# Opening of a fused attention and tree feed-forward kernel: where weight row sums, block 0's products and the W_in load are done

### What is the reference?

```python
def attn(x, Wq, bq, Wk, bk, Wv, bv):            # x: (2, 4096, 512)
    q, k, v = [unit(x @ W.T + b) for W, b in ((Wq, bq), (Wk, bk), (Wv, bv))]
    # unit(a) = ifft(fft(a) / (abs(fft(a)) + 1e-8)).real
    s = cumsum(ifft(fft(k) * fft(v)).real, axis=1)
    return ifft(fft(s) * conj(fft(q))).real

def ffn(x, W_in, b_in, W_out):                  # 8 trees of 255 nodes, depth 7
    logits = x @ W_in.T + b_in
    # each tree walks from its root, right where the logit is over 0;
    # dmap is 1 on the nodes of that path
    return (silu(logits) * dmap) @ W_out.T

x = x + attn(layernorm(x), ...)
x = x + ffn(layernorm(x), ...)
```

### What was edited?

The step with i = -1 and the opening become one list per engine, `first()`. The largest row entries of all weights (`tensor_reduce` on VectorE, and 16 passes on ScalarE for W_out) give way to sums of absolute values on ScalarE's accumulator: one pass each for W_q, W_k, W_v, four for W_in, four for W_out. W_in is queued behind the projection weights instead of behind block 0's transposes. All folds and the peak of W_in stand ahead of the projections on TensorE's list. For block 0 the products of k with v and of the sum with q go from GpSimd to VectorE, and the Nyquist row (`sp_`) goes from VectorE to GpSimd. In step 0 both remaining low parts of W_out stand right after the split of `xn2`, and the reciprocals stand between the trees. The loop from step 1 on is as before.

```diff
-        scan_out = take(J * D)
-        xn2 = scan_out.rearrange("p (j d) -> p j d", j=J)
+        xn2 = take(J * D).rearrange("p (j d) -> p j d", j=J)
+        abs_s = arena[:, spot[0] - 2 * J * D:spot[0]]
...
-        dft_s = win_mem[:, 6144:7168].rearrange("p (k f) -> p k f", k=2)
+        dft_s = win_mem[:, 7168:8192].rearrange("p (k f) -> p k f", k=2)
...
-            for j in range(J):
-                sp.wait_ge(xn1_lo_ready, j + 1)
-                transpose(j, xt, xt_ready)
-            sp.dma_start(win_s.rearrange("p (k w) -> p k w", k=KT),
-                         w_in_t.rearrange("(k p) w -> p k w", p=P)).then_inc(win_in, 16)
-            sp.dma_start(ident[:, :], eye).then_inc(win_in, 16)
-            sp.dma_start(wout_s.rearrange("p (m d) -> p m d", d=D), w_out_v).then_inc(wout_in, 16)
...
+            def first():
+                sp.dma_start(win_s.rearrange("p (k w) -> p k w", k=KT),
+                             w_in_t.rearrange("(k p) w -> p k w", p=P)).then_inc(win_in, 16)
+                sp.dma_start(ident[:, :], eye).then_inc(win_in, 16)
+                sp.wait_ge(x_loaded, 16)
+                sp.dma_start(xr, xa).then_inc(xr_ready, 16)
+                for j in range(J):
+                    sp.wait_ge(xn1_lo_ready, j + 1)
+                    transpose(j, xt, xt_ready)
+                sp.wait_ge(ln1_done, J)
+                sp.wait_ge(xr_ready, 16)
+                sp.dma_start(xa, x_v[1]).then_inc(x_loaded, 16)
+                sp.dma_start(wout_s.rearrange("p (m d) -> p m d", d=D), w_out_v).then_inc(wout_in, 16)
...
+                for j in range(J):
+                    sp.wait_ge(proj_full, 6)
+                    sp.wait_ge(xn1_lo_ready, J + j + 1)
+                    transpose(j, xt, xt_ready)
 
...
-+            def first():
+                pe.wait_ge(cleared, 1)
+                bias_fold()
+                fold_tile(Q, 0)
+                bound_of(Q)
+                fold_tile(Q, 1)
+                fold_tile(Q, 2)
+                bound_of(K)
+                fold_tile(Q, 3)
+                bound_of(V)
+                for m in range(KT):
+                    fold_tile(K, m)
+                for m in range(3):
+                    fold_tile(V, m)
+                pe.wait_ge(win_in, 16 * 3)
+                peaks_in_row(G_IN)
+                fold_tile(V, 3)
+                peak_to_all(G_IN)
+                pe.wait_ge(xt_ready, 16 * J)
+                project(0, Q)
+                project(0, K)
+                project(0, V)
+                peaks_in_row(G_OUT)
+                peak_to_all(G_OUT)
+                pe.wait_ge(const_in, 16 * N_CONST)
+                pe.wait_ge(z_hi_ready, 2)
+                pe.wait_ge(z_lo_ready, 1)
+                pe.wait_ge(sp_z_lo_ready, 1)
+                for j in range(J):
+                    inverse_transform(j)
...
+            def abs_rows(src, width, column, pieces):
+                if pieces:
+                    act.wait_ge(rows_summed, pieces)
+                act.activation(abs_s[:, 0:width], src, ACT.Abs, accum_out=column).then_inc(rows_summed, 1)
+            def projection_rows(q):
+                act.wait_ge(proj_in[q], 16)
+                abs_rows(wnat_s[:, q].rearrange("p k d -> p (k d)"), KT * D, mx[:, q, 0:1], q)
+            def win_rows(c):
+                act.wait_ge(win_in, 16 * 3)
+                abs_rows(chunks(win_s)[c], WIDTH, mx[:, G_IN, c:c + 1], 3 + c)
+            def wout_rows(c):
                 act.wait_ge(wout_in, 16)
+                abs_rows(chunks(wout_s)[c], WIDTH, mx[:, G_OUT, c:c + 1], 3 + PIECES + c)
...
+            def first():
+                act.wait_ge(cleared, 2)
+                act.activation(root_warm[:, :], ln_eps[:, :], ACT.Sqrt)
+                projection_rows(Q)
+                projection_rows(K)
+                std(0, mv1, rs1, ln1_mv, ln1_std)
+                fold_high(0)
+                projection_rows(V)
+                high(0, xn1, ln1_done, xn1_hi_ready)
+                for m in range(1, KT):
+                    fold_high(m)
+                for c in range(PIECES):
+                    win_rows(c)
+                    fold_high(KT + c)
+                for m in range(KT):
+                    fold_high(2 * KT + m)
+                act.wait_ge(consts_done, 1)
+                std(1, mv1, rs1, ln1_mv, ln1_std)
+                win_high(0)
+                evac_re(0, Q)
+                evac_im(0, Q)
+                square(0, Q)
+                win_high(1)
+                root(0, Q)
+                evac_re(0, K)
+                evac_im(0, K)
+                square(0, K)
+                win_high(2)
+                root(0, K)
+                win_high(3)
+                evac_re(0, V)
+                evac_im(0, V)
+                square(0, V)
+                act.activation(sp_den[:, :], sp_raw[:, :], ACT.Abs).then_inc(sp_abs_ready, 1)
+                act.wait_ge(xt_ready, 16 * J)
+                root(0, V)
+                for c in range(PIECES):
+                    wout_rows(c)
+                high(1, xn1, ln1_done, xn1_hi_ready)
+                act.wait_ge(z_sum, 1)
+                act.activation(z_hi[:, 0:2, :], prod[:, 0], ACT.Copy).then_inc(z_hi_ready, 1)
+                act.activation(z_hi[:, 2:4, :], prod[:, 2], ACT.Copy).then_inc(z_hi_ready, 1)
+                wout_high(0)
+                wout_high(1)
...
+            def first():
...
+                sum_squares(0, Q)
+                add_eps(0, Q)
+                q_unit(0)
+                sum_squares(0, K)
+                add_eps(0, K)
+                sum_squares(0, V)
+                pool.wait_ge(ss_ready, 3)
+                pool.wait_ge(sp_inv_ready, 1)
+                for q in (Q, K, V):
+                    p = slice(32 * q, 32 * q + 1)
+                    ins = pool.tensor_tensor(sp_hat[0:1, q, :], sp_raw[p, :], sp_den[p, :], ALU.mult)
+                ins.then_inc(sp_hat_ready, 1)
+                pool.wait_ge(sp_hat_ready, 1)
+                pool.tensor_tensor(sp_kv[:, :], sp_hat[:, K, :], sp_hat[:, V, :], ALU.mult).then_inc(sp_kv_ready, 1)
+                pool.wait_ge(sp_cum_ready, 1)
+                pool.tensor_tensor(sp_z[:, :], sp_cum[:, :], sp_hat[:, Q, :], ALU.mult).then_inc(sp_z_ready, 1)
+                pool.wait_ge(sp_z_ready, 1)
+                pool.tensor_scalar(sp_z_hi[:, :], sp_z[:, :], 1.0, None, ALU.mult).then_inc(sp_z_hi_ready, 1)
+                pool.wait_ge(sp_z_hi_ready, 1)
+                pool.tensor_tensor(sp_z_lo[:, :], sp_z[:, :], sp_z_hi[:, :], ALU.subtract).then_inc(sp_z_lo_ready, 1)
...
+            def first_bind():
+                dve.wait_ge(k_hat_ready, 1)
+                kr, ki, vr, vi = raw[:, K, 0:2], raw[:, K, 2:4], raw[:, V, 0:2], raw[:, V, 2:4]
+                dve.tensor_tensor(prod[:, 0], kr, vr, ALU.mult)
+                dve.tensor_tensor(prod[:, 1], ki, vi, ALU.mult)
+                dve.tensor_tensor(prod[:, 2], kr, vi, ALU.mult)
+                dve.tensor_tensor(prod[:, 3], ki, vr, ALU.mult).then_inc(bound, 1)
+            def first_unbind():
+                dve.wait_ge(cum_ready, 1)
+                dve.wait_ge(q_hat_ready, 1)
+                qr, qi, sr, si = raw[:, Q, 0:2], raw[:, Q, 2:4], cum[:, 0:2], cum[:, 2:4]
+                dve.tensor_tensor(prod[:, 0], sr, qr, ALU.mult)
+                dve.tensor_tensor(prod[:, 1], si, qi, ALU.mult)
+                dve.tensor_tensor(prod[:, 2], si, qr, ALU.mult)
+                dve.tensor_tensor(prod[:, 3], sr, qi, ALU.mult).then_inc(z_prod, 1)
+                dve.wait_ge(z_prod, 1)
+                dve.tensor_tensor(prod[:, 0], prod[:, 0], prod[:, 1], ALU.add)
+                dve.tensor_tensor(prod[:, 2], prod[:, 2], prod[:, 3], ALU.subtract).then_inc(z_sum, 1)
+            def first_z_low():
+                dve.wait_ge(z_hi_ready, 2)
+                dve.tensor_tensor(z_lo[:, 0:2], prod[:, 0], z_hi[:, 0:2], ALU.subtract)
+                dve.tensor_tensor(z_lo[:, 2:4], prod[:, 2], z_hi[:, 2:4], ALU.subtract).then_inc(z_lo_ready, 1)
+            def first():
+                dve.wait_ge(dft_in, 16 * 2)
+                for q in (Q, K, V):
+                    dve.tensor_reduce(mx[:, q, 1:KT + 1], b_nat[:, :, q:q + 1], AX_X, ALU.max, apply_absolute_value=True)
+                dve.tensor_tensor(b_pair[:, :, 0, :], b_nat[:, 0:2, :], b_nat[:, 2:4, :], ALU.add)
+                dve.tensor_tensor(b_pair[:, :, 1, :], b_nat[:, 0:2, :], b_nat[:, 2:4, :],
+                                  ALU.subtract).then_inc(b_pair_ready, 1)
+                even_rows(Q)
+                dve.tensor_tensor(w_odd[:, Q], wnat_s[:, Q, 0:2], wnat_s[:, Q, 2:4],
+                                  ALU.subtract).then_inc(odd_rows_ready[Q], 1)
+                dve.wait_ge(x_loaded, 16)
+                stats(0, xa, st1, mv1, ln1_stat, ln1_mv)
+                scale_group(Q)
+                normalise(0, xa, xn1, mv1, rs1, ln1_std, ln1_rstd, ln1_done)
+                fold_low(0)
```

(231 more changed lines are left out.)

250 lines of the change are left out of this document (67 added, 183 removed).

### What does the profiler show before the change?

One profiled execution on the slowest core, in us unless ns is written; L12 is line 12 of the kernel. 1 busy time (PEld: TensorE's weight loads), 2 busy tenths in 40 slices (PEclk: granted clock), 3 DMA queues, 4 the chain that ended last, 5 costly groups with the idle time before them and its releaser, 6 DMA issues.

```text
span 2076.2 us, 40944 instructions
## 1 busy us (share of the span) xinstructions
PE 2001.7 (96%) x15384; PEld 1484.2 (71%) x15384; DVE 1729.0 (83%) x2802; ACT 1051.0 (51%) x1941; POOL 794.2 (38%) x620
## 2 busy tenths in 40 slices
PE   8189999999999999999999999999999999999988
PEld 6177777777777777777777777777777777777755
DVE  6878888888898888888888889888888888888883
ACT  2565445564544555444556544455554445554442
POOL 1524344333434434343443343343334344343330
PEclk9689999999999999999999999999999999999999
DMA  7012111111110111111111111111111101111100
GB/s 272 20 31 52 51 31 34 47 40 51 51 51 20 40 51 40 51 51 40 30 40 41 50 51 51 30 30 51 40 51 51 48 23 40 49 42 51 41 11 21
DMA packets 163324, 96.74 MB, mean 47 GB/s; under 512 B 137954, under 2 KB 138466, under 8 KB 162786
## 3 DMA queue, kind: packets, MB, share of 16 engines
q1 hardware_dynamic: 163298, 96.40, 17.1%
HBM read 29.26 MB, written 16.78 MB: 22 GB/s over the span
## 4 chain that ended last, share of the span: by engine, by line
PE 93%; DVE 0%; issue 0%; ACT 0%; POOL 0%; DMA 0%; SPq 0%; DVEq 0%; ACTq 0%; POOLq 0%
PE bank_a L443 55%; PE bank_b L503 16%; PE bank_c L503 16%; PE bank_c L443 3%; PE bank_b L487 3%; DMA arena<-xn_pair 0%; POOL arena L793 0%; ACT wout_mem L651 0%; DVE st L842 0%; POOL arena L788 0%; SPq L308 0%; DVE arena L855 0%; DVE arena L987 0%; DVE arena L995 0%; DVE xn_pair L862 0%
## 5 line engine op out<-in xcount | busy, mean ns | idle before, releaser
L443 PE MATMUL bank_a<-arena,win_mem 128*128 128x256 f16 x6144 | 711.2, 273 | 13.0 <-DMA arena<-xn_pair 13.0
L443 PEld LDWEIGHTS bank_a<-arena,win_mem 128*128 128x128 f16 x6144 | 603.0, 98 | 84.7 <-DMA arena<-xn_pair 13.2
L443 PE MATMUL bank_a<-arena,wf_hi 128*128 128x256 f16 x3072 | 505.8, 273 | 1.7 <-ACT arena L606 1.7
L443 PE MATMUL bank_a<-arena,wf_lo 128*128 128x256 f16 x1536 | 419.0, 273 | 0.0
L638 ACT ACTIVATE arena<-bank_a,bias_in,s_logit 128x256 f32<-128x256 f32 x512 | 257.6, 561 | 212.3 <-DVE dec L947 211.2
L503 PE MATMUL bank_c<-wout_mem,arena 128*128 128x512 f16 x1536 | 342.0, 379 | 0.0
L503 PE MATMUL bank_b<-wout_mem,arena 128*128 128x512 f16 x1536 | 336.7, 379 | 0.0
L788 POOL TENSOR_TENSOR arena<-arena 128x512 f32<-128x512 f32 x96 | 125.2, 1304 | 545.7 <-ACT arena L626 545.6
L443 PEld LDWEIGHTS bank_a<-arena,wf_hi 128*128 128x128 f16 x3072 | 299.4, 98 | 36.6 <-ACT arena L606 2.0
L503 PEld LDWEIGHTS bank_b<-wout_mem,arena 128*128 128x128 f16 x1536 | 150.3, 98 | 181.2
L503 PEld LDWEIGHTS bank_c<-wout_mem,arena 128*128 128x128 f16 x1536 | 150.3, 98 | 167.6
(11 more groups left out here) (148 smaller groups left out, 2741.7 us busy)
## 6 DMA issues: line engine op xcount, KB each, us to landing
arena<-in_x SPq DMA_DIRECT2D x32, 512.0 KB, 3.4
arena<-arena SPq DMA_DIRECT2D x32, 512.0 KB, 2.9
out<-arena SPq DMA_DIRECT2D x64, 256.0 KB, 2.0
wout_mem<-in_w_in_t SPq DMA_DIRECT2D x1, 4096.0 KB, 12.6
arena<-in_w_out_t SPq DMA_DIRECT2D x1, 4096.0 KB, 24.1
arena<-xn_pair SPq DMA_TRANSPOSE x128, 3.2
win_mem<-in_wq SPq DMA_DIRECT2D x1, 1024.0 KB, 8.2
win_mem<-in_wk SPq DMA_DIRECT2D x1, 1024.0 KB, 11.2
```

What stands on the lines that cost most here:

```text
L443: mm = pe.matmul(bank, a, b, start=(n == 0), stop=(n == len(pairs) - 1))
```

### How long did it take before?

| what | value |
|---|---|
| median of 3 runs | 2080.25 us (2077.61 to 2081.31) |
| profiled execution, its own time | 2077.97 us |
| span of its profile | 2076.2 us |
| mean granted TensorE clock | 0.984 |
| TensorE busy | 2001.7 us (96%) |
| VectorE busy | 1729.0 us (83%) |
| ScalarE busy | 1051.0 us (51%) |
| GpSimd busy | 794.2 us (38%) |

### What was predicted before the run?

The prediction took TensorE to bound the loop, leaving only the opening to gain: 9 us from an earlier inverse transform plus 4 us net from the first decision's wait, 13 us in all, so 2067.0 us, range 2060.0 to 2075.0.

### What happened to the run time?

The edit hardly moved the run time (-0.45%).

| | median, us | ratio to before, 95% interval |
|---|---|---|
| before, beside it | 2077.91 | |
| after | 2069.11 (2068.46 to 2070.72) | 0.9955 [0.9944, 0.9966] |

The kernel got 8.8 us faster; 13 were forecast. Beside the later runs the kernel before took 2079.70 and 2078.37 us; its executions lie between 2076.5 and 2082.6 us, so a microsecond or two between medians means little. The profiled span went from 2076.2 to 2067.2 us. VectorE's busy time fell from 1729.0 to 1710.6 us, GpSimd's from 794.2 to 778.3, ScalarE's rose from 1051.0 to 1060.2.

A forecast was written before the change was run, and what follows sets the result against it.

The forecast's parts named there:

- TensorE bounds the loop, so only the opening counts: Whole kernel: TensorE hardly waits in the loop, so time moves only before block 0's feed-forward stage runs freely.
- W_in is loaded by 29 us, its scale comes near 49, and the projections start 3 us later at no cost: Opening: W_in, queued behind W_v, lands by about 29 us; scale 10 us earlier, near 49; projections' 3 us delay costs nothing.
- From the scale to the transform it takes 45 us again: Opening, W_in's scale to block 0's inverse transform: VectorE's 40 us of work plus 5 us waiting on ScalarE, again 45.
- the gain up to the transform: Opening, the 41.6 us wait: block 0's inverse transform starts near 95 us instead of 103.9, 9 us gained.
- The 6.3 us wait for the first decision: Step 0: one low part and both reciprocals (3.3 us) leave; wait nearly goes, reciprocals give back about 2; net 4 us.

### Why was the prediction right, and short by a third?

The main cause of the gain: the scale of W_in is there at 47.6 us instead of 58.8, and block 0's products run on VectorE, so the inverse transform of block 0 starts at 96.8 us instead of 103.9. With W_in queued late again the scale and the transform both came 7.8 us later and the kernel took 2079.4 us, as much as the kernel before (ratio 0.9998, 0.9988 to 1.0008). With the products back on GpSimd the transform started 6.1 us later and the kernel took 2076.2 us, which keeps less than half of the gain (ratio 0.9982, against 0.9955 with the whole change). By the traces the start of the transform adds up so: 11.2 us from the earlier scale, 5.7 from the moved products, and 9.9 lost in the stretch between them, to waits that the new lists bring in. That leaves 7.0.

- **TensorE bounds the loop, so only the opening counts.** Right. The transform starts 7.0 us earlier, block 1's residual 9.3 us earlier (170.85 us, before 180.11), and the span is 9.0 us shorter.
- **W_in is loaded by 29 us, its scale comes near 49, and the projections start 3 us later at no cost.** Right: ScalarE began on W_in at 26.9 us, the scale was there at 47.6, and the projections started at 45.7 us instead of 43.8. What makes it early is the place of the row passes in the lists, together with the load. The early load in the kernel before gained nothing (ratio 1.0004), since VectorE reached the rows only at 47.4 us all the same. With the early load kept and W_in's row passes back on VectorE between the fold parts, the kernel took 2068.7 us, as fast as with ScalarE's accumulator (2069.1). So for W_in the accumulator itself gained nothing.
- **From the scale to the transform it takes 45 us again: 40 of work and 5 of waits for ScalarE.** This is the step that failed. It took 49.2 us (47.6 to 96.8): about 37 of work and 12.2 of waits. The 5 us left out what GpSimd's new list does to ScalarE. There q's unit (the division of q by its magnitude) stands ahead of K's sum of squares, so ScalarE waited 6.29 us for that sum and VectorE 6.15 us for ScalarE. With K's sum put first, and nothing else changed, the stretch took 45.1 us, the transform started at 91.8 us and the kernel took 2063.9 us. So the gain up to the transform was 7.0 us and not 9, though the scale came earlier than forecast.
- **The 6.3 us wait for the first decision nearly goes, as a low part of W_out and q's reciprocals leave the place ahead of it; the reciprocals, now between the trees, give back 2: net 4.** Its sign was right, its size and its reason were not. From the start of the transform (7.0 us gained) to block 1's residual (9.3) the change brought 2.3 us. The reciprocals weren't what the decision waited for: in the kernel before, VectorE was through with them and idled 4.49 us for ScalarE's last high part of W_out. And the wait cost more than its 6.3 us, which the sum left out: TensorE's granted clock fell to 0.50 (1.2 GHz) at its end, and 24 matmuls behind it took 5.32 us instead of 2.78. The wait went and this tail went, but new waits came, and the inverse transform itself now ran 7.0 us at the low clock where it had run 5.1. In sum TensorE idled 6.5 us of the stretch instead of 8.1; how the 2.3 us divide between waits and clock is not shown. What the new step 0 loses lies in its order: block 2's statistics stand behind a low part of W_out that waits 3.35 us for ScalarE, then ScalarE waits 3.9 us for the statistics, and VectorE 4.2 us for the first silu. With the statistics ahead of that low part, and the reciprocals left between the trees, the kernel took 2064.6 us, 4.5 less than with the change as it stands.

GpSimd idled from 58.4 to 61.9 us ahead of q's unit, while K's squares, whose sum stands behind it, lay ready from 59.4. The Trainium skill, "PSUM — Partial Sum Buffer", section "Engine vs sequencer instructions", says that "ScalarE/VectorE/GpSimdE queues are strict FIFO". The trace agrees: the sum began at 66.3, right behind q's unit.

Not tried: both repairs in one kernel. What the two waits cost together stays open, and so does what the rest of the 9.9 us is made of.

### What carries over to other kernels?

When a list of one engine is rearranged, follow each item of the other lists back to what it waits for, and what stands ahead of that on its engine: an item that waits for a late result holds back all behind it. Here two such places, each mended by moving one short item, cost about 5 us apiece (5.2 and 4.5 by medians). A load or a reduction is worth moving earlier only where the engine that uses it is free to take it up: the early load alone gave nothing, and which engine reduced W_in's rows made no difference. And a wait of TensorE can cost more than its length: behind one of 6.3 us, 24 matmuls took 5.32 us instead of 2.78.

### What did the runs show of the hardware?

The same operation on VectorE took longer beside GpSimd. The normalisation of two 128x512 tiles took 1.00 us in the kernel after and 2.69 us where q's unit ran at that time on GpSimd (63.7 to 68.3 us). Two low parts of 128x2048 took 4.61 us with GpSimd idle (W_out's, at 96.6 us in the kernel after) and 6.63 us in the kernel before, beside block 0's products; a product on GpSimd took up to 3.32 us there, and 1.25 us with VectorE idle (at 65.0 us in the kernel after). The Trainium skill, "SBUF — State Buffer", section "SBUF: two separate sides", states that the port pair which the two engines share is an exclusive lock, held for the whole instruction. The trace agrees: q's first product on GpSimd took 3.20 us at 61.87 us, beside a low part of 2.25 us on VectorE that began at 61.70, and the second took 1.25 us with VectorE idle. The first is 1.95 us longer, and the two instructions overlap by 2.1 us. Not every pair does this: with K's sum put first, two reciprocals on VectorE took 3.36 us and a sum on GpSimd beside them 1.27; with GpSimd idle the reciprocals took 3.37.

The single-row products of the Nyquist row, 1x256, took 3.60 us for three on VectorE in the kernel before and 2.55 us on GpSimd in the kernel after. That doesn't compare the engines: the 3.60 us lay beside block 0's products on GpSimd. The row's product with q took VectorE 1.25 us there, and 0.40 us (at 99.53 us, with the products back on GpSimd) in a gap of GpSimd's work; on GpSimd it took 0.71.

TensorE's granted clock went down while it idled and stayed down for some microseconds of work. Behind the long waits of the opening it was at 0.50 (1.2 GHz) for the first 7.0 us of the inverse transform in the kernel after (96.8 to 103.8) and 5.1 us in the kernel before (103.9 to 109.0). In the kernel before it fell again at 136.3 us, TensorE having idled since about 131, and was back at 143.1.
